# The first layer's bias and the residual x: summed by an accumulating DMA instead of on GpSimd

### What does this kernel compute?

```python
h = relu(layernorm(x))                       # x: (16, 512, 256)
x = x + (adj @ h) @ weight + bias            # first layer; bias: (256,)
h = relu(layernorm(x))
h0 = h
for _ in range(3):                           # second layer, gated
    a = adj @ h                              # in_mat and out_mat are both adj
    z = sigmoid(lin([a, a], w3) + lin(h, u3))
    r = sigmoid(lin([a, a], w4) + lin(h, u3))
    v = tanh(lin([a, a], w5) + lin(r * h, u5))
    h = (1 - z) * h + z * v
x = x + h
```

### What was edited?

`bias_row` (128 x 256) goes. SyncE loads the bias, repeated four times by the host, into the whole of `x2` of each row (4 KB per partition, 512 KB per row where `bias_row` took 128 KB), the first in the place of `bias_row`, the second behind the load of U3. GpSimd then issues, for each row, one DMA that adds x from memory onto that buffer (512 KB). `residual` adds the projection to `x2` in place. The eight GpSimd sums over 128 x 256 are gone.

```diff
         w_sum = sb("w_sum", [P, 6, J, D])
         w_hi = sb("w_hi", [P, 6, J, D], F32R)
         w_lo = sb("w_lo", [P, 6, J, D], F32R)
-        bias_row = sb("bias_row", [P, D])
         bias_raw = sb("bias_raw", [P, 2, 3, J])
         gate_bias = sb("gate_bias", [P, 3, J])

...
         x_loaded = [[sem(f"x_loaded{s}_{b}") for b in range(J)] for s in range(ROWS)]
         adj_loaded = [sem(f"adj_loaded{k}") for k in range(T)]
         w_loaded = [sem(f"w_loaded{w}") for w in range(6)]
-        bias_row_loaded, gate_bias_loaded = sem("bias_row_loaded"), sem("gate_bias_loaded")
+        gate_bias_loaded = sem("gate_bias_loaded")
         out_stored = sem("out_stored")

         first_squared, first_near_moved, first_opposite_moved = (
...
         w_lo_ready = [sem(f"w_lo_ready{w}") for w in range(6)]
         gate_bias_ready = sem("gate_bias_ready")

-        stats_ready, var_ready, vareps_ready, rstd_ready, shift_ready, xn_ready, xb_ready, x2_ready = (
-            sem(f"{k}_ready") for k in ("stats", "var", "vareps", "rstd", "shift", "xn", "xb", "x2"))
+        bias_loaded, xb_ready = ([sem(f"{k}{s}") for s in range(ROWS)] for k in ("bias_loaded", "xb_ready"))
+        stats_ready, var_ready, vareps_ready, rstd_ready, shift_ready, xn_ready, x2_ready = (
+            sem(f"{k}_ready") for k in ("stats", "var", "vareps", "rstd", "shift", "xn", "x2"))

         adj_done, proj_done, turned = sem("adj_done"), sem("proj_done"), sem("turned")
         hu_done, r_done, z_done, v_done = (sem(f"{k}_done") for k in ("hu", "r", "z", "v"))
...

             def load_adj(k):
                 sp.dma_start(adj_raw[:, k, :], adj_t[:, k, :]).then_inc(adj_loaded[k], 16)
+
+            def load_bias(s):
+
+                sp.dma_start(x2[s][:], l0_bias.partition_broadcast(P)).then_inc(bias_loaded[s], 16)

             load_x(0, 0)
             load_adj(0)
...
             load_x(1, 0)
             sp.dma_start(w_sum[:, W0], l0_weight).then_inc(w_loaded[W0], 16)
             load_x(1, 1)
-            sp.dma_start(bias_row[:], l0_bias.partition_broadcast(P)).then_inc(bias_row_loaded, 16)
+            load_bias(0)
             for w, g in ((W4, 1), (W3, 0), (W5, 2)):
                 if w == W4:
                     sp.dma_start(w_sum[:, U3], u_weights[:, 0]).then_inc(w_loaded[U3], 16)
+                    load_bias(1)
                 sp.dma_start(w_sum[:, w], gate_weights[:, g, 0]).then_inc(w_loaded[w], 16)
             sp.dma_start(w_sum[:, U5], u_weights[:, 1]).then_inc(w_loaded[U5], 16)
             sp.dma_start(bias_raw[:], gate_biases).then_inc(gate_bias_loaded, 16)
...
                 pool.wait_ge(w_loaded[w], 16)
                 pool.dma_start(w_sum[:, w], gate_weights[:, g, 1], accum_op=ALU.add).then_inc(w_sum_ready[w], 16)

-            def add_bias(s, b):
-
-                pool.wait_ge(xn_ready, T * s + HALF * (b + 1))
-                for t in range(b * HALF, (b + 1) * HALF):
-                    ins = pool.tensor_tensor(xs[s][:, t, :], xs[s][:, t, :], bias_row[:], ALU.add)
-                ins.then_inc(xb_ready, 1)
+            def add_row(s):
+                pool.wait_ge(bias_loaded[s], 16)
+                pool.dma_start(x2[s][:], x[s], accum_op=ALU.add).then_inc(xb_ready[s], 16)

             pool.wait_ge(consts_ready, 1)
             inverse_std(0, 0)
...
             adj_rest(2)
             inverse_std(1, 0)
             weight_rest(pool, W0)
-            pool.wait_ge(bias_row_loaded, 16)
-            add_bias(0, 0)
+            add_row(0)
             inverse_std(1, 1)
-            add_bias(0, 1)
+            add_row(1)
             gate_sum(W4, 1)
             inverse_std(2, 0)
             inverse_std(2, 1)
-            add_bias(1, 0)
-            add_bias(1, 1)
             weight_rest(pool, U3)
             gate_sum(W3, 0)
             weight_rest(pool, W4)
...
                 dve.tensor_tensor(to, sums, high.bitcast(F32), ALU.subtract).then_inc(a_lo_ready, 1)

             def residual(s, b):
-                dve.wait_ge(xb_ready, J * s + b + 1)
+                dve.wait_ge(xb_ready[s], 16)
                 dve.wait_ge(proj_done, J * s + b + 1)
                 dve.tensor_tensor(x2[s][:, half(b), :], proj_bank[s][b][:].rearrange("p (t d) -> p t d", d=D),
-                                  xs[s][:, half(b), :], ALU.add).then_inc(x2_ready, 1)
+                                  x2[s][:, half(b), :], ALU.add).then_inc(x2_ready, 1)

             def split_state(q, s):

...

         "adj_t": np.asarray(adj).reshape(4, P // 4, T, P, T).transpose(3, 4, 0, 2, 1).reshape(P, T, N),
         "l0_weight": tiled(np.asarray(L0_gnn_weight).T),
-        "l0_bias": np.asarray(L0_gnn_bias),
+        "l0_bias": np.broadcast_to(np.asarray(L0_gnn_bias), (T, D)),
         "gate_weights": np.stack(gates, axis=1),
         "u_weights": np.stack([tiled(L1_gnn_u3_w), tiled(L1_gnn_u5_w)], axis=1),
         "gate_biases": np.stack(biases).transpose(3, 0, 1, 2),
```

### Where does the old version spend its time?

One profiled execution on the slowest core, in us unless ns is written; L12 is line 12 of the kernel. 1 busy time (PEld: TensorE's weight loads), 2 busy tenths in 40 slices (PEclk: granted clock), 3 DMA queues, 4 the chain that ended last, 5 costly groups with the idle time before them and its releaser, 6 DMA issues.

```text
span 158.3 us, 2547 instructions; the slowest of 8 cores (156.4 to 158.3 us)
## 1 busy us (share of the span) xinstructions
PE 145.3 (92%) x652; PEld 116.6 (74%) x652; DVE 113.4 (72%) x228; ACT 76.2 (48%) x138; POOL 33.7 (21%) x53
## 2 busy tenths in 40 slices
PE   5579899849999999999999999999999999999990
PEld 5446498627888886788888888888888888888890
DVE  0386989999589858896856968549685496544884
ACT  3235623652378347285423954239443394133831
POOL 1155681980923000400040000400004000000000
PEclk9969999995999999999999999999999999999999
DMA  4999304031053110311022110211102211011003
GB/s 107 217 225 284 130 0 70 0 35 33 2 70 80 22 33 0 83 50 50 21 62 54 44 44 4 68 50 50 33 0 66 53 42 41 0 69 65 0 4 133
DMA packets 10078, 9.48 MB, mean 60 GB/s; under 512 B 2320, under 2 KB 7312, under 8 KB 10064
## 3 DMA queue, kind: packets, MB, share of 16 engines
q1 hardware_dynamic: 8992, 7.88, 18.2%
q0 software_dynamic: 1072, 1.44, 5.4%
HBM read 4.59 MB, written 1.05 MB: 36 GB/s over the span
## 4 chain that ended last, share of the span: by engine, by line
PE 62%; DVE 10%; SPq 8%; DMA 7%; issue 7%; POOL 2%; ACT 2%; DVEq 1%; ACTq 0%; POOLq 0%
PE ps_a L358 18%; PE ps_z L367 6%; PE ps_z L368 6%; PE ps_z L369 6%; SPq L250 6%; DMA xs<-x 6%; PE ps_v L368 5%; PE ps_v L367 5%; PE ps_v L369 5%; PE ps_r L367 3%; PE ps_r L368 3%; PE ps_r L369 3%; DVE nat_lo L726 2%; POOL xs L294 2%; DVE stats L680 1%
## 5 line engine op out<-in xcount | busy, mean ns | idle before, releaser
L338 POOL DMA_DIRECT2D staging<-staging x16 | 7.9, 498 | 64.8 <-DVE staging L773 64.8
L358 PE MATMUL ps_a<-adj_hi,nat_hi 128*128 128x512 f32 x56 | 17.2, 430 | 2.7 <-ACT nat_hi L550 2.7
L358 PE MATMUL ps_a<-adj_hi,nat_lo 128*128 128x512 f32 x56 | 17.1, 423 | 2.6 <-DVE nat_lo L726 2.2
L564 ACT ACTIVATE a_hi<-ps_a 128x512 fp32r<-128x512 f32 x14 | 8.1, 594 | 21.1 <-PE ps_a L358 21.1
L734 DVE TENSOR_TENSOR a_lo<-ps_a,a_hi 128x512 fp32r<-128x512 f32 x14 | 9.5, 685 | 11.3 <-ACT a_hi L564 11.3
L358 PEld LDWEIGHTS ps_a<-adj_hi,nat_lo 128*128 128x128 f32 x56 | 11.2, 204 | 7.0 <-issue 4.7
L358 PE MATMUL ps_a<-adj_lo,nat_hi 128*128 128x512 f32 x56 | 16.1, 409 | 0.0
L358 PEld LDWEIGHTS ps_a<-adj_hi,nat_hi 128*128 128x128 f32 x56 | 11.1, 204 | 5.6 <-issue 3.1
L801 DVE TENSOR_TENSOR r<-ps_r,hu 128x512 f32<-128x512 f32 x12 | 8.3, 692 | 8.0 <-PE ps_r L369 8.0
L603 ACT ACTIVATE r<-r,gate_bias 128x512 f32<-128x512 f32 x12 | 8.4, 722 | 11.6 <-DVE r L801 11.6
L825 DVE TENSOR_TENSOR v<-v,z 128x512 f32<-128x512 f32 x10 | 6.9, 693 | 9.3 <-ACT v L629 9.3
(11 more groups left out here) (107 smaller groups left out, 350.4 us busy)
## 6 DMA issues: line engine op xcount, KB each, us to landing
staging<-staging SPq DMA_DIRECT2D x60, 32.0 KB, 1.9
xs<-x SPq DMA_DIRECT2D x4, 256.0 KB, 7.4
staging<-adj_t SPq DMA_DIRECT2D x4, 256.0 KB, 7.0
outs<-xs SPq DMA_DIRECT2D x32, 32.0 KB, 1.9
w_sum<-gate_weights SPq DMA_DIRECT2D x3, 256.0 KB, 8.7
w_sum<-gate_weights POOLq DMA_DIRECT2D x3, 256.0 KB, 4.4
staging<-staging POOLq DMA_DIRECT2D x20, 32.0 KB, 1.8
w_sum<-u_weights SPq DMA_DIRECT2D x2, 256.0 KB, 9.0
```

Source lines behind the costliest of these rows:

```text
L338: pool.dma_start(landed_square(e, (e + 2) % G), state_square(e, (e + 2) % G)).then_inc(opposite_moved[c], 16)
L358: return pe.matmul(mix_bank[q][j][:], rows[s][:, k, tile(j)], columns[:, k, :], start=start, stop=stop, skip_group_check=True)
L564: act.activation(to, sums, ACT.Copy).then_inc(a_hi_ready, 1)
```

### How long did it take before?

| | |
|---|---|
| median of 3 runs | 161.69 us (160.34 to 161.98) |
| the profiled execution | 159.97 us |
| its span, slowest core | 158.3 us (cores: 156.4 to 158.3) |
| TensorE matmul busy | 145.3 us, 92% of the span |
| VectorE busy | 113.4 us, 72% |
| ScalarE busy | 76.2 us, 48% |
| GpSimd busy | 33.7 us, 21% |
| DMA share and rate, 12 to 16 us | 0.97, 285 GB/s |
| DMA share and rate, 16 to 20 us | 0.32, 117 GB/s |
| granted clock 32 to 36 us, 36 to 40 us | 1.00, 0.57 |
| GpSimd's weight subtractions (L190) at 31.33 and 33.39 us | 1.46 us, 1.55 us |

### What was expected?

Up to 36 us a chain (residual of row 0, second layernorm, four low parts) was taken to bound the kernel, not TensorE's rate. A 2.2 us loss less a 2.1 us gain, about nothing, gave 161.8 us, range 159.8 to 164.2 us.

### Did it help?

Change in run time: +0.83%.

| | before | after |
|---|---|---|
| median of 20 runs | 160.18 us (159.6 to 161.98) | 162.16 us (160.46 to 163.46) |
| ratio | | 1.0083, 95% interval 1.0055 to 1.0112 |
| span of the profiled cores, in order | 157.8, 157.3, 158.2, 156.4, 158.2, 157.6, 158.3, 158.2 | 157.4, 156.5, 157.3, 157.2, 160.8, 158.5, 156.8, 159.0 |
| their mean | 157.75 us | 157.9 us |

The kernel became slower, by 0.8% by the ratio and by 2.0 us (1.2%) by the medians. The ratio and the span means that follow leave disturbed runs out; the medians are of all runs. In the two profiled executions the mean core hardly moved (+0.2 us), but the slowest went from 158.3 to 160.8 us. Over more executions both moved: the mean of the eight spans was 158.35 us in 16 executions of the kernel after and 157.55 us in 19 of the kernel before, and the longest span 160.1 us against 158.3 us.

A forecast was written before the change was run, and what follows sets the result against it.

The forecast's parts named there:

- What bounds the stretch: Up to 36 us a VectorE chain binds, not TensorE's rate; its gains or losses move the end by about as much.
- The gain: VectorE's low parts: without 2.9 us of GpSimd sums, 2.9/5.9 of the 4.3 us lost comes back, 2.1 us.
- 1.2 us each: Four low parts on VectorE beside GpSimd's work: 4.86 us together, against 0.41 us for such an operation with GpSimd idle.
- The loss: Residual of row 0 waits for its transfer, landing near 25.2 us instead of standing at 23.04 us: 2.2 us lost.
- The 6.5 us for the transfer alone: Row 0's 512 KB accumulating transfer, issued near 17.1 us, would alone take about 6.5 us and land near 23.7 us.
- The 1.5 us for sharing: Row 0's transfer, shared with the remaining loads, would land near 25.2 us instead of 23.7 us.
- The faster outcome that the prediction allowed: Transfer hardly slowed by loads, TensorE's shorter idle sparing the 0.57 clock stretch: 159.3 us; chance 0.2 for over 1% faster.
- the loads end near 21.5 us: Added 0.9 MB of loads, some 3 us at 285 GB/s, move the end of the loads from 18.4 us to 21.5 us.
- the forecast of +0.1 us: Whole kernel: loss of 2.2 us minus gain of 2.1 us, about nothing; chance 0.5 for within 1%.

### Why was the prediction right in its number, and which terms were mis-sized?

**The cause.** Moving row 0's sum from GpSimd to an accumulating transfer makes VectorE wait for its landing, and that costs more than freeing GpSimd gives back. With all of the change's transfers kept but no wait for row 0's buffer, the kernel took 156.6 us (0.979 of the kernel before); the changed kernel took 162.2 us (1.008). With row 1 alone moved to transfers it took 156.6 us (0.979), with row 0 alone 163.9 us (1.026).

**What bounds the stretch: right.** The prediction said that a chain through VectorE (the residual of row 0, the second layernorm, the four low parts of its output, on which TensorE waits) bounds the kernel before 36 us, and that what the chain gains or loses moves the end by about as much. Taking the bias sums out altogether moved TensorE's first product on the state of the second layer from 38.8 to 41.6 us (over the cores) to 35.4 to 37.4 us, 4.3 us in the mean, and the time to 0.979 of the kernel before, 3.4 us.

**The gain: the mechanism was right, but a term was missing.** The step was that VectorE lost 4.3 us beside 5.9 us of GpSimd work and would get back 2.9/5.9 of it, 2.1 us. It got back 3.8 us: from the start of the residual to the end of the low parts 12.5 us became 8.7 us, and the low parts themselves went from 4.86 to 1.42 us. What the sums themselves had cost was close to the 2.1 us: VectorE's 128x2 `shift`, the two `xn` behind it and the first low part took 0.62, 1.65 and 0.95 us beside them, and 0.13, 0.72 and 0.41 us clear of GpSimd's sums and subtractions, so 2.0 us more. But the low parts had not taken 1.2 us each, as the prediction read them. The second and third, beside GpSimd's two weight subtractions, took 1.50 and 2.23 us, 2.9 us more than 0.41 us each, and the prediction left these subtractions where they stood. With the sums gone the first of them ends before the low parts, where it holds up only a 128x2 operation (1.16 us instead of 0.13 us), and the second, which waits for ScalarE's high part, starts as the low parts end. So another 1.9 us came back. By the Trainium skill (SBUF — State Buffer, section Who interferes with whom) VectorE and GpSimd share a pair of ports, and a VectorE instruction with two inputs in SBUF contends with GpSimd instructions that read SBUF. The trace agrees with that rule for the low parts, which read `xn` and `nat_hi`; the `xn` operations, with one tensor as input, were slowed too (1.65 us for two against 0.72 us).

**The loss: the mechanism was right, the size was not.** The step was that row 0's transfer would be issued at 17.1 us, land near 25.2 us (6.5 us alone, 1.5 us for sharing with the loads) and delay the residual by 2.2 us. The residual started at 25.8 to 28.4 us, 3.5 us later than before in the mean of the cores, and at 28.41 us on the slowest. In the mean the transfer was issued 0.5 us later than that (17.6 us) and took 8.9 us instead of 8.1 us; on the slowest core it took 11.7 us. The 6.5 us for the transfer alone were too many (4.4 us and another 1.8 us make 6.2 us, and with the later loads held back the same 512 KB took 5.2 to 6.2 us on the eight cores). The 1.5 us for sharing were too few: beside the loads it took 7.6 to 11.7 us, so sharing cost 2 to 6 us. With row 1's accumulation moved out of the stretch, its bias load put last, and the loads left in it, row 0's transfer still took 9.4 to 11.5 us. The kernel with the loads held back differs from that one mainly by the loads, so it is the loads that hold row 0's transfer up. The faster outcome that the prediction allowed (159.3 us) rested on a transfer hardly slowed by them.

The trace shows how. On the slowest core, in 16 to 20 us, SyncE's queue moved 0.86 MB and GpSimd's 0.01 MB, although its transfer had been issued at 16.52 us. With the later loads held back, the three cores that issued it between 16.1 and 16.8 us had moved 0.11 to 0.35 MB by 20 us. The prediction had the loads end near 21.5 us; beside the accumulations the last of them landed only at 23 to 30 us, against 19 to 20 us in the kernel before. By the Trainium skill (DMA: Bandwidth & Descriptors, section Issuing engines are not separate DMA queues) transfers started from SyncE and from GpSimd run on the same 16 DMA engines and interleave. The trace agrees that they run on the same engines and overlap in time (in 20 to 24 us SyncE's queue took 29.6% of their time and GpSimd's 76.8%), but the shares were far from even before 20 us. What sets the shares, and why the landing differs so much from core to core, no run here takes apart.

**What the sum left out besides.** Two things. First, the wait is not only the chain's: TensorE's second projection needs a low part that stands behind the residual on VectorE, so TensorE idled up to 5.7 us there, and on the slowest core it was granted 0.50 of its clock in the 4 us that followed. From the end of that wait to the first product on the low parts it needed 6.2 us, and 3.9 us for the same products before, its idle taken off. The kernel before had paid for a low clock too (0.57 at 36 to 40 us), so the two partly cancel. Second, the landing differs by 2.6 us between the cores, and the metric is the slowest core: from the kernel before to the kernel after the mean span moved by 0.8 us and the longest by 1.8 us (means over 19 and 16 executions).

**How much of the hit is luck.** A gain of 3.8 us stood against an estimated 2.1, and a loss of 3.5 us on the mean core and 5.4 us on the slowest against an estimated 2.2. The measured 162.16 us lies 0.4 us above the forecast of 161.8 us, but two things made it so near. Both terms were too small, by about a factor of two, on opposite sides of the sum. And the forecast of +0.1 us was added to 161.69 us, the median of three runs of the kernel before; its median over 20 runs is 160.18 us. The change itself, forecast as about nothing, was 0.8% by the ratio and 2.0 us by the medians.

### What carries over to other kernels?

A sum that moves from an engine into an accumulating transfer gains a landing time: ask when the consumer wants it, and what is still queued on the same DMA engines at the moment it can be issued. Here the row wanted 5 us after issue, amid the loads, lost 4 us when it was moved alone (163.9 us against 159.7 us), and the row wanted 10 us after issue, behind the loads, won 3 us (156.6 us); only the second should be moved. And when work is taken off an engine that slows another one, look at what follows it in the queue: the work behind moves forward, and where it lands can be worth as much as the work removed (here 1.9 us beside 2.0 us).

### What was not expected of the hardware?

- The same accumulating transfer of 512 KB took 5.2 to 6.2 us from issue to landing on eight cores in a stretch with few loads, and 7.6 to 11.7 us beside the loads, and in the first 3.5 us after its issue GpSimd's queue moved 0.01 MB on the slowest core. The quiet 512 KB took 0.8 to 1.8 us more than the 4.4 us of a 256 KB one.
- In 16 executions of the changed kernel the longest and the shortest span of the eight cores lay 3.65 us apart in the mean, and in 19 of the kernel before 1.5 us, although the cores run the same program.
- A 128x2 operation on VectorE that takes 0.13 us took 1.17 us when it met a weight subtraction of GpSimd, without the sums: it started at 29.33 us, the subtraction ran from 29.20 to 30.48 us, and both ended within 0.1 us. A low part of 128x256 beside a subtraction of 1.46 us took 1.50 us. In these two the time went by the GpSimd instruction, and not by the size of VectorE's own.
